# Moving the output products and one set of transposes a step later on TensorE, and the work that reads them later on VectorE

## The diff under test

The parts of `outputs` go into steps 5, 7, 9 and 10, and `d_turn(t, 0)` into step 11. On VectorE `biases` stands ahead of `moments`, one `best8` comes between each of `moments`, `variance` and `add_eps`, and `times_hidden(t, q, 0, t0)` comes behind the last `best8`.

```diff
-OUT_SLOTS = (5, 7, 8, 9)
+OUT_SLOTS = (5, 7, 9, 10)
...
-                    if n == 10:
+                    if n == 11:
                         d_turn(t, 0)
...
                 if more:
                     weight_sum(nxt, r)
                     parts_out(nxt, r, 1)
+                if more:
+                    biases(nxt, r)
+                if comes(t + 2):
+                    best8(t + 2, q, 4)
                 if not first:
                     moments(t - 1)
-                if more:
-                    biases(nxt, r)
+                if comes(t + 2):
+                    best8(t + 2, q, 5)
                 if not first:
                     variance(t - 1)
                 if comes(t + 2):
-                    best8(t + 2, q, 4)
-                    best8(t + 2, q, 5)
+                    best8(t + 2, q, 6)
                 if not first:
                     add_eps(t - 1)
+                if comes(t + 2):
+                    step.mark(best8(t + 2, q, 7))
                 if first:
                     dve.wait_ge(S["hid_done"], len(HB[0]) + (t0 // TG + 1) * CG * EB)
                 times_hidden(t, q, 0, t0)
-                if comes(t + 2):
-                    best8(t + 2, q, 6)
-                    step.mark(best8(t + 2, q, 7))
```

## The program it belongs to

```python
sim = jnp.einsum('pbnhd,hkpd->pbnhk', q, keys)        # 8 heads, 2 x 32 scores
sx, ix = jax.lax.top_k(sim[0], TOPK)
sy, iy = jax.lax.top_k(sim[1], TOPK)
all_scores = (sx[..., :, None] + sy[..., None, :]).reshape(B, N, HEADS, TOPK * TOPK)
...
scores, pk = jax.lax.top_k(all_scores, TOPK)
wd = table_down[indices]
wu = table_up[indices]
h = jnp.einsum('bnd,bnhkd->bnhk', xn, wd)
h = jax.nn.gelu(h, approximate=False) * jax.nn.softmax(scores, axis=-1)
out = jnp.einsum('bnhk,bnhkd->bnd', h, wu)
...
x = _layernorm(x + out, axis=-1)
```

## Where the time went without the edit

| what | value |
|---|---|
| median of 3 runs | 869.21 us (867.1 to 870.94) |
| the profiled execution's own time | 871.65 us |
| its span | 869.9 us |
| mean granted TensorE clock | 0.973 of full speed |
| busy: TensorE / VectorE / ScalarE / GpSimd | 93% / 74% / 81% / 44% |
| chain that ended last | TensorE 79%, VectorE 8%, ScalarE 7% |
| ScalarE's L987, once a tile, starts at | 646.19, 662.75 and 679.20 us |
| TensorE's L704 at 650.16 us waited for ScalarE (weight load) | 0.19 us |

### Profiler output for the unedited kernel

How to read it: one execution, slowest core, us unless ns; L and a number is a source line. 1 busy time by engine, 2 the same in 40 slices (tenths; PEclk the granted TensorE clock), 3 DMA queues, 4 the chain that set the end, 5 groups by cost and what they waited for, 6 DMA issues and landing times.

```text
span 869.9 us, 19155 instructions
## 1 busy us (share of the span) xinstructions
PE 804.9 (93%) x4531; PEld 614.1 (71%) x4531; DVE 640.1 (74%) x3425; ACT 705.2 (81%) x1239; POOL 386.3 (44%) x507
## 2 busy tenths in 40 slices
PE   5896899989867899999999999988999999999997
PEld 5332555756425678888888888866788888888886
DVE  3456566872057289999999999922999999999982
ACT  3786363455586899999999999868999999999996
POOL 1100005413121356656656557623566566565652
PEclk9998999999987999999999999999999999999999
DMA  8000000000000000000000000000000000000000
GB/s 216 1 0 0 0 1 0 0 1 0 0 0 1 1 1 5 5 6 3 3 6 3 3 6 5 5 7 0 2 5 8 3 3 6 3 3 6 3 4 10
DMA packets 13976, 7.23 MB, mean 8 GB/s; under 512 B 1372, under 2 KB 13808, under 8 KB 13936
## 3 DMA queue, kind: packets, MB, share of 16 engines
q1 hardware_dynamic: 13936, 6.78, 2.9%
HBM read 4.68 MB, written 2.10 MB: 8 GB/s over the span
## 4 chain that ended last, share of the span: by engine, by line
PE 79%; DVE 8%; ACT 7%; issue 3%; DMA 1%; SPq 1%; POOL 0%; DVEq 0%; ACTq 0%; POOLq 0%
PE ps L514 25%; PE ps L511 14%; PE ps L704 11%; PE ps L710 9%; PE ps L746 6%; PE ps L655 3%; PE ps L679 2%; PE ps L681 2%; PE ps L680 2%; ACT arena L864 1%; ACT arena L868 1%; DVE arena L1112 1%; PE ps L603 1%; DMA arena<-in_x 1%; PE ps L647 1%
## 5 line engine op out<-in xcount | busy, mean ns | idle before, releaser
L514 PE MATMUL ps<-ident,arena 128*128 128x128 f32 x1933 | 295.4, 275 | 9.2 <-DMA arena<-in_x 8.9
L514 PEld LDWEIGHTS ps<-ident,arena 128*128 128x128 f32 x1933 | 243.5, 142 | 51.4 <-issue 8.4
L979 ACT ACTIVATE arena<-ps,arena 128x512 f32<-128x512 f32 x384 | 276.8, 721 | 1.9 <-PE ps L710 1.6
L972 ACT ACTIVATE arena<-ps,arena 128x512 bf16<-128x512 f32 x384 | 274.3, 715 | 2.5 <-PE ps L704 1.8
L704 PE MATMUL ps<-sel,att_lo 128*128 128x512 f32 x384 | 192.5, 502 | 1.2 <-ACT arena L979 0.7
L439 POOL TENSOR_TENSOR arena<-arena 128x512 f32<-128x512 f32 x128 | 131.6, 1050 | 105.4 <-DVE arena L1266 100.2
L710 PE MATMUL ps<-arena,neg_ident 128*128 128x512 bf16 x384 | 146.9, 383 | 8.2 <-ACT arena L972 8.2
L1334 DVE SCALAR_TENSOR_TENSOR arena<-ps,arena 128x512 f32<-128x512 f32 x128 | 95.8, 749 | 48.8 <-PE ps L511 48.3
L448 POOL TENSOR_TENSOR arena<-arena 128x512 f32<-128x512 f32 x64 | 81.8, 1278 | 90.8 <-DVE arena L1334 90.8
L704 PEld LDWEIGHTS ps<-sel,att_lo 128*128 128x128 f32 x384 | 73.2, 191 | 18.7 <-ACT arena L979 13.0
L746 PEld LDWEIGHTS ps<-up,arena 128*128 128x128 f32 x512 | 76.1, 191 | 8.3 <-DVE arena L1341 2.0
(11 more groups left out here) (188 smaller groups left out, 1417.8 us busy)
## 6 DMA issues: line engine op xcount, KB each, us to landing
arena<-in_x SPq DMA_DIRECT2D x4, 512.0 KB, 6.2
out<-arena SPq DMA_DIRECT2D x32, 64.0 KB, 1.6
arena<-in_table_down SPq DMA_DIRECT2D x1, 512.0 KB
arena<-in_ffn_wq SPq DMA_DIRECT2D x1, 512.0 KB, 7.1
w<-in_W SPq DMA_DIRECT2D x2, 256.0 KB, 6.0
up<-in_table_up SPq DMA_DIRECT2D x1, 512.0 KB, 6.7
wsq<-in_squares SPq DMA_DIRECT2D x1, 320.0 KB
arena<-in_keys SPq DMA_DIRECT2D x2, 64.0 KB
```

The lines of the kernel that those rows point to most:

```text
L514: return mm(dst, src, idn, is_transpose=True, start=start, stop=stop, skip_group_check=True)
L972: f(pen[n % 2], ps[:, n % RING, :], ACT.Relu, bias=cutb[q][:, h:h + 1], scale=-BIG).then_inc(S["a_pen"], 1)
L979: f(mexp[n % 2], ps[:, n % RING, :], ACT.Exp, bias=nbias[q][:, h:h + 1]).then_inc(S["a_exp"], 1)
```

## Measured

Change in run time: +0.41%.

The changed kernel took 871.8 us (median of 20 runs, 869.91 to 876.62), the kernel before 868.66 us in 20 runs beside it. The ratio is 1.0041, 95% interval 1.0024 to 1.0058: slower by 0.41%, about 3.6 us.

What follows compares the result with a forecast made beforehand. Three engines were taken as nearly full in a 16.5 us tile; VectorE's later drop, 0.5 less 0.22, about 0.3 us a tile over some 28 tiles, adds 8 us, a little taken off: 876 us, range 866 to 883.

Steps and rivals of the forecast that it cites:

- The subtraction: Per tile: VectorE's drop delay of 0.5 us less 0.22 us slack leaves about 0.3 us, 8 us over some 28 tiles.
- Step 10 starts only 0.29 us sooner, held by ScalarE's cut behind the small sum: TensorE's step 10: 0.45 us leaves step 8, but ScalarE's cut ends at 647.03, so start moves only from 647.37 to 647.08.
- The moments, the lower product and the drop come later by so much: On VectorE: moments from 646.90 to 648.05, lower product from 648.35 to 649.50, next tile's drop from 649.58 to 650.1.
- The slack of VectorE is the 0.22 us wait at the gated cut, and behind it VectorE works without a stop: Gated cut at 654.29 waits 0.22 us for TensorE; afterwards VectorE has no wait until the next small sum.
- The way to the other side: TensorE around step 0: evener steps remove its 0.19 us wait, VectorE's later product stays hidden; about 863 us; faster 0.19.

## Looking back

### Why the prediction was right in its direction and wrong in its size

The forecast was 876 us, about 0.8% slower; measured were 871.8 us beside 868.66, 0.41% slower. The direction held, and the size was twice too large. The prediction said that later transposes delay VectorE's next drop, that a wait of VectorE takes up a part of the delay, and that the rest lengthens every tile. The delay came as forecast. The subtraction failed: the waits were large enough to take up nearly all of it, so by the forecast's own sum almost no loss should have been left. That the kernel is slower all the same comes in part from collisions with GpSimd that the forecast didn't have, and so much of its right direction was luck.

**The main cause.** The last part of the outputs in step 10 and the lower transposes in step 11 make VectorE start the next tile's drop 0.56 us later (4.25 us behind the small sum instead of 3.69, mean of 11 tiles). VectorE's waits for TensorE later in the tile take up 0.55 us of it. With them used up, a loop sets the time of a tile, where TensorE, 99.7% busy over the second group's tiles, had set it before: from VectorE's small sum over ScalarE's cut and TensorE's steps 10 and 11 to VectorE's lower product and drop, and through VectorE's work back to the small sum. Whatever VectorE loses on this way now counts: the tile takes 16.50 us instead of 16.41. Four runs show it. With the outputs alone put back into steps 5, 7, 8 and 9, the ratio to the kernel before was 0.9993 (0.9967 to 1.0019) and the tile 16.41 us (at the same granted clock about 1 us of the loss stayed). Four searches of 0.38 us together, added to VectorE, left the kernel before as it was (0.9998, 0.9976 to 1.0019) and made the changed kernel 1.0088 (1.0058 to 1.0118), its tile 0.24 us longer. And VectorE's new order without TensorE's part gave 0.9994 (0.9970 to 1.0019), so the order itself is no cause.

**Step 10 starts only 0.29 us sooner, held by ScalarE's cut behind the small sum: right.** It starts 0.88 us behind the tile's logarithm on ScalarE instead of 1.18, and its weight load waits 0.34 us for ScalarE there.

**The moments, the lower product and the drop come later by so much: right.** Expected behind the logarithm were 1.86, 3.31 and 3.9 us, measured 1.87, 3.32 and 3.93. (For the drop the prediction also says 0.6 us later, but its two times are 0.5 us apart, and 0.5 is what its sum uses.) Adding up distances from rows of the kernel before worked, as the instructions between these points are the same.

**The slack of VectorE is the 0.22 us wait at the gated cut, and behind it VectorE works without a stop: wrong.** This is the step that failed, twice. The 0.22 us were one tile's wait as its bracket shows it; the brackets of the next tiles have 0.49, 0.20 and 0.28 us. And the bracket is less than what VectorE can catch up: from the first pair sum to this cut it took 1.46 us in the mean of 11 tiles, and 1.11 us in the changed kernel, where it has no wait. So the wait was worth 0.34 us. And 1.9 us later stood a second wait, at the copy of the turned parts: from the cut to the copy the kernel before took 1.92 us, of which 0.23 are a wait if the 1.69 us of the changed kernel with the four searches, the least of all, hold none. The timeline before shows it only as a hole between two rows:

```profile
654.96 1.12 DVE L1275 MAX8 arena<-arena 128x8 f32<-128x66 f32 x8
656.21 0.69 DVE L1327 CAST att_lo<-ps 128x512 fp32r<-128x512 f32 x1
```

The searches end at 656.08, and the copy has no bracket behind it, as its idle time is short. So the slack was about 0.58 us and not 0.22, and of the 0.56 us nothing should have been left.

**What is left in an ordinary tile is something else.** The whole tile grew by 0.09 us, and 0.09 us is what VectorE loses between two small instructions of `cuts`, L1290 and L1291, which now fall together with GpSimd's copies: L1290 ran from 658.44 to 658.72 us beside a copy that ran from 658.40 to 658.69, and took 0.28 us instead of 0.17. This was not in the forecast. It is read from the traces of two executions of the changed kernel. The collision is gone in the kernel with the outputs put back, which keeps a wait of 0.09 us ahead of it, and in the changed kernel with the searches, which reaches L1290 0.38 us later; no kernel was made to take away the collision alone. The tiles of the first group grew by 0.04 us (16.444 to 16.489, logarithm to logarithm, 13 tiles), those of the second by 0.075 (16.417 to 16.492, 12 tiles): 1.5 us in all.

**The last two tiles of the first group were not thought of.** (The tiles are worked through in two groups of 16.) There GpSimd also splits values for the second group's hidden values. They took 34.43 us before and 35.38 us after, 0.95 us more. In the changed kernel VectorE meets these splits twice in a tile, here in the first of the two:

```profile
539.72 0.63 POOL L362 CAST xn_hi<-xnT 128x512 fp32r<-128x512 f32 x1
540.42 1.27 POOL L364 TENSOR_TENSOR xn_lo<-xnT,xn_hi 128x512 fp32r<-128x512 f32 x1
```
```profile
539.73 0.75 DVE L1291 TENSOR_TENSOR arena<-arena 128x120 f32<-128x120 f32 x1
540.40 0.28 DVE L1245 MAX8 arena<-arena 128x8 f32<-128x32 f32 x2
540.60 1.13 DVE L1297 TENSOR_TENSOR arena<-arena 128x8 f32<-128x8 f32 x1
```

L1297 takes about 0.15 us in ordinary tiles. The kernel before met the splits too, in the first of the two tiles with L1290 in place of L1291:

```profile
543.86 0.45 DVE L1290 TENSOR_TENSOR arena<-arena 128x8 f32<-128x8 f32 x1
544.23 0.27 DVE L1291 TENSOR_TENSOR arena<-arena 128x120 f32<-128x120 f32 x1
...
544.62 1.05 DVE L1297 TENSOR_TENSOR arena<-arena 128x8 f32<-128x8 f32 x1
```

In the second tile its L1297 was short, while that of the changed kernel took 1.13 us again. From L1290 to the next small sum the two tiles took 3.18 and 3.12 us before and 3.50 and 3.49 us after, which is 0.69 of the 0.95 us.

The kernel with the outputs put back took 35.25 us for these two tiles. Its ratio to the kernel before (0.9993) shows no loss, but its runs at a granted clock of 0.980 took 868.42 to 869.28 us, about 1 us more than the 867.25 to 868.13 us of the kernel before. That agrees with the two longer tiles; no kernel was made to change them alone.

With the 1.5 us of the other tiles they make 2.4 us. Behind the last logarithm the changed kernel is 0.45 us shorter (26.93 us against 27.38), which leaves 2.0 of the 3.6 us (interval 2.1 to 5.0). In the profiles the stretch between the two groups grew as well, from 49.20 to 50.89 us, but the granted clock was 0.97 there before and 0.93 after, and two kernels that are no slower, the one with VectorE's new order alone and the kernel before with the searches, took 50.16 and 50.18 us for it. What makes up the rest of the loss stays open.

**The way to the other side** was that evener steps take away TensorE's 0.19 us wait for ScalarE around step 0, down to 863 us. That wait did go, but TensorE got a new one at step 10 (0.34 us), as the loop through VectorE sets the pace.

### What to carry to other kernels

Where two engines run near full in a loop, add up the waits of the one that you delay along the whole loop and as a mean of several tiles, the short holes without a bracket too: the delay costs only what is left over. A chain of instructions that keep their distances can be moved on paper to 0.02 us, as long as nothing else in it becomes the last to be waited for: for the kernel with the outputs put back such a sum put the lower product at 3.05 us behind the logarithm, and it came at 3.22. The slack cannot be read from one wait. And work on VectorE between two waits is free until the waits are used up: try it with a few idle instructions of about that size, in both kernels.

### What the hardware showed that was not expected

Small VectorE operations with two inputs in SBUF become long while GpSimd works. L1297 (128x8) took 1.13 us at 540.60 and ended at 541.73, just behind GpSimd's L364, which ended at 541.69; L1319 (128x8), 0.24 us in the median of the kernel before, took 0.68 us in that of the changed kernel, because the biases now stand beside the sum of the gated heads:

```profile
644.31 1.28 POOL L448 TENSOR_TENSOR arena<-arena 128x512 f32<-128x512 f32 x1 [2.18 <-DVE arena L1334]
```
```profile
644.93 0.68 DVE L1319 TENSOR_TENSOR arena<-arena 128x8 f32<-128x8 f32 x1
```

It ends at 645.61, GpSimd's sum at 645.59. The two searches at 540.40, with one input, keep their 0.28 us in the middle of the split. The profile counts such time as busy: VectorE's share rose from 74% to 75% with the same instructions. The Trainium skill, "SBUF — State Buffer", section "Who interferes with whom", says that a VectorE instruction with two SBUF inputs contends with a GpSimd instruction that reads SBUF, and that one with at most one SBUF input, outside the two-port modes, does not; its section "Summary: rules for kernel authors" says that in the first case the second one to issue is blocked until the first finishes. The trace agrees in all three: L1297 and L1319 end 0.04 and 0.02 us behind GpSimd's instruction, and the searches keep their length.

The granted clock fell at the start of the second group's hidden values in both profiles of the changed kernel (for the stretch 561.0 to 611.9 us it is 0.93, for the answering stretch of the kernel before 0.97). TensorE had stood 2.88 us for ScalarE's last normalisation, and the first matmuls behind it took 0.63 us instead of 0.39, which is 1.2 instead of 2.4 GHz:

```profile
571.47 0.49 PE L679 MATMUL ps<-xn_hi,down_hi 128*128 128x512 f32 x1 [2.88 <-ACT arena L997]
...
573.78 0.63 PE L679 MATMUL ps<-xn_hi,down_hi 128*128 128x512 f32 x1
...
575.92 0.40 PE L679 MATMUL ps<-xn_hi,down_hi 128*128 128x512 f32 x1
```

The kernel before had stood 2.91 us in the same place and ran these matmuls at 2.4 GHz from the second on. Three kernels that are no slower than the kernel before had the low clock there too in their profiles (VectorE's new order alone, the outputs put back, the searches added to the kernel before), and the changed kernel with the searches, which is slower still, did not. So a single profile doesn't tell whether the change has part in it.
